# Routed experts on one core: a block table formed with one expert per partition, down weights rounded earlier, and 135 expert blocks written out

## The diff under test

`NBLK` becomes 135. In `last_step`, `blocks_of_experts` works on 8 partitions, one per expert, and PE forms the running sums over experts (`count_blocks`) and the table's two lines (`look_up`, a sum over the 8 partitions of zeros and ones, 135 columns) with matmuls in fp32. `finish_table` moves from behind `hidden` of n = 5 to behind `hidden_low` of n = 3 and has two operations. Of the down weights DVE rounds parts 0 and 1 itself ahead of `rows_low(0)`, subtracting each at once; ACT rounds only part 2, ahead of `rows_high(0)`. The loops of PE, ACT and DVE are written out, and PE loads one expert number per block, for the block that follows, behind `block_gate_up`. The counts of steps, waits and tiles follow.

```diff
-NBLK = BLOCKS + 1
+NBLK = BLOCKS
...
-        def first_blocks():
+        def blocks_of_experts():
...
-            link(ending, e.tensor_copy(counts[:, :], SM[0][:, 0:E]))
-            link(ending, e.tensor_scalar(cum_i[:, :], counts[:, :], float(P - 1), None, ALU.add))
+            link(ending, e.tensor_scalar(cum_i[:, :], count_out, float(P - 1), None, ALU.add))
             link(ending, e.tensor_scalar(cum_i[:, :], cum_i[:, :], P.bit_length() - 1, None, ALU.logical_shift_right))
-            link(ending, e.tensor_copy(nb, cum_i[:, :]))
...
-        def experts_of_blocks():
...
-            link(ending, e.tensor_tensor(work, blk, per_block(incl), ALU.is_ge))
-            e.tensor_reduce(eb, work, AX.X, ALU.add)
...
-        def rows_of_blocks():
...
-            link(ending, e.tensor_tensor(row, work, per_block(rise), ALU.mult))
-            link(ending, e.tensor_reduce(rb, row, AX.X, ALU.add))
+            e.tensor_copy(blocks_own, cum_i[:, :]).then_inc(blocks_known, 1)
+        def experts_reached():
+            dve.wait_ge(counted, 2)
+            e.tensor_copy(blocks_before, before_out)
+            link(ending, e.tensor_tensor(blocks_upto, before_out, blocks_own, ALU.add))
+            e.tensor_scalar(reached_by[:, 0, :], block_no, blocks_before, None, ALU.is_ge)
+            e.tensor_scalar(reached_by[:, 1, :], block_no, blocks_upto, None, ALU.is_ge)
+            e.scalar_tensor_tensor(row_start, blocks_before, -float(P), region_of, ALU.mult, ALU.add)
+            link(ending, e.tensor_scalar(spare_end, blocks_upto, -float(P), float(E * REGION), ALU.mult, ALU.add))
+            link(ending, e.tensor_tensor(spare_end, spare_end, is_last, ALU.mult))
+            e.tensor_tensor(row_end, spare_end, row_start, ALU.subtract).then_inc(blocks_known, 1)
...
         def finish_table():
-            link(ending, e.scalar_tensor_tensor(rb, numbers[:, 0:NBLK], float(P), rb, ALU.mult, ALU.add))
-            link(ending, e.tensor_scalar(rb, rb, excl[0:1, 0:1], None, ALU.add))
...
-            e.tensor_copy(table[:, 0, :], rb)
-            e.tensor_copy(table[:, 1, :], eb).then_inc(table_ready, 1)
+            dve.wait_ge(counted, 3)
+            e.scalar_tensor_tensor(table[:, 0, :], block_no[0:1, :], float(P), row_out, ALU.mult, ALU.add)
+            e.tensor_copy(table[:, 1, :], expert_out).then_inc(table_ready, 1)
...
-            for n, part in ((2, first_blocks), (3, experts_of_blocks), (4, rows_of_blocks), (5, finish_table)):
+            blocks_of_experts()
+            hidden(dve, m, 2, h_f)
+            hidden_low(dve, m, 2, h_f, h_h, h_l)
+            experts_reached()
+            hidden(dve, m, 3, h_f)
+            hidden_low(dve, m, 3, h_f, h_h, h_l)
+            finish_table()
+            for n in (4, 5):
                 hidden(dve, m, n, h_f)
-                part()
                 hidden_low(dve, m, n, h_f, h_h, h_l)
         for m in range(HALF - 1):
...
         def count():
             pe.wait_ge(*small.read(HALF - 1, "lga"))
-            e.matmul(SM[0][:, 0:E], all_ones[:, :], member[:, :], start=True, stop=True).then_inc(counted, 1)
+            e.matmul(count_out, member[:, :], all_ones[:, 0:1], start=True, stop=True).then_inc(counted, 1)
+        def count_blocks():
+            pe.wait_ge(blocks_known, 1)
+            e.matmul(before_out, before[0:E, 0:E], blocks_own, start=True, stop=True).then_inc(counted, 1)
+        def look_up():
+            pe.wait_ge(blocks_known, 2)
+            for out_, begins, ends in ((expert_out, number, number_off), (row_out, row_start, row_end)):
+                e.matmul(out_, begins, reached_by[:, 0, :], start=True, stop=False)
+                op = e.matmul(out_, ends, reached_by[:, 1, :], start=False, stop=True)
+            op.then_inc(counted, 1)
         def last_step(m):
...
                 gate_up(pe, m, n, rT_h, rT_l)
+                if n == 3:
+                    count_blocks()
+                if n == 5:
+                    look_up()
                 shared_down(pe, m, n - 2, h_h, h_l)
...
+        act.wait_ge(down_in, 16 * FCE)
+        act.wait_ge(hl_ready, FCS * HALF)
+        e.activation(wd_h[0:fe[LATE], LATE, :, :], wd_f[0:fe[LATE], LATE, :, :], ACT.Copy).then_inc(down_high, 1)
         rows_high(0, 0)
         rows_high(1, 1)
-        act.wait_ge(down_in, 16 * FCE)
-        act.wait_ge(table_ready, 1)
...
-        for n in range(FCE):
-            e.activation(wd_h[0:fe[n], n, :, :], wd_f[0:fe[n], n, :, :], ACT.Copy).then_inc(down_high, 1)
...
-        with act.Fori(1, NBLK // 2 - 2) as j:
-            for u in range(2):
-                step(2 * j + u + 2, u, j)
...
+        for b in range(NBLK + 1):
             step(b, b % 2)
...
-        rows_low(0, 0)
-        rows_low(1, 1)
-        for n in range(FCE):
-            dve.wait_ge(down_high, n + 1)
-            e.tensor_tensor(wd_l[0:fe[n], n, :, :], wd_f[0:fe[n], n, :, :], wd_h[0:fe[n], n, :, :].bitcast(f32),
-                            ALU.subtract).then_inc(down_low, 1)
...
+        dve.wait_ge(down_in, 16 * FCE)
+        for n in range(LATE):
+            hi, lo, raw_ = down_part(n)
+            if n == 1:
+                dve.wait_ge(stage_split, CHUNKS)
+            link(e.tensor_copy(hi, raw_))
+            e.tensor_tensor(lo, raw_, hi.bitcast(f32), ALU.subtract).then_inc(down_low, 1)
+        rows_low(0, 0)
+        rows_low(1, 1)
+        dve.wait_ge(down_high, 1)
+        hi, lo, raw_ = down_part(LATE)
+        e.tensor_tensor(lo, raw_, hi.bitcast(f32), ALU.subtract).then_inc(down_low, 1)
...
                 scale_weights()
-        with dve.Fori(0, (NBLK - 2 - AHEAD_OF_LOOP) // 2) as j:
-            for u in range(2):
...
-            always = not isinstance(b, int)
-            if always:
-                if m not in chosen:
-                    chosen[m] = expert_of(b)
...
-            if always:
-                if m - 2 not in chosen:
-                    chosen[m - 2] = expert_of(b - 2)
-                elif m < 5:
-                    chosen[m + 1] = expert_of(b + 1)
-                earlier = chosen[m - 2]
...
+        chosen = {0: expert_of(0)}
+        def step(b, u):
+            if b < NBLK:
+                block_gate_up(b, u, chosen[b])
...
+            if b + 1 < NBLK:
+                chosen[b + 1] = expert_of(b + 1)
+            if b + 2 < NBLK:
+                turn_rows(b + 2, u)
+            if 1 <= b <= NBLK:
                 turn_hidden(b - 1, 1 - u)
-            if always or b >= 2:
-                down(b - 2, u, earlier)
...
-        with pe.Fori(0, NBLK // 4 - 1) as j:
-            chosen = {}
-            for m in range(2, 6):
-                step(4 * j + m, m % 2, m, j, chosen)
...
+        for b in range(NBLK + 2):
+            if b == 2:
+                pe.wait_ge(down_low, FCE)
```

More of the change, by code:

```diff
@@ L170, in sandwich_kernel @@
         R = 4
-        assert NBLK % 2 == 0 and CHUNKS == SEQS
+        assert CHUNKS == SEQS
         phase = ExitStack()
@@ L1967, in sandwich_kernel @@
             with shared:
-                work, row = (arena[0:1, k * NBLK * E:(k + 1) * NBLK * E].rearrange("a (b x) -> a b x", x=E) for k in range(2))
                 LAST_CHUNK = 2 * T * D + C * S - 2 * F
-                assert 2 * NBLK * E <= LAST_CHUNK
+                blocks_own, blocks_before, blocks_upto, row_start, spare_end, row_end, is_last = (cum[:, k:k + 1] for k in range(7))
+                block_no, region_of, number, number_off = (
+                    numbers[:, 0:NBLK], numbers[:, NBLK:NBLK + 1], numbers[:, NBLK + 1:NBLK + 2], numbers[:, NBLK + 2:NBLK + 3])
+                count_out, before_out = SM[0][0:E, 0:1], SM[0][0:E, 8:9]
+                expert_out, row_out = SM[0][0:1, 16:16 + NBLK], SM[0][0:1, 256:256 + NBLK]
                 def chunk_of(k):
@@ L2353, in step @@
                             rows_high(b + 2, u)
-                        if not isinstance(b, int) or 1 <= b <= NBLK:
+                        if 1 <= b <= NBLK:
                             hidden_turned(b - 1, 1 - u)
-                        if not isinstance(b, int) or b >= 2:
-                            result(b - 2, u, b // 2 - 1 if isinstance(b, int) else j)
-                    for b in range(4):
-                        step(b, b % 2)
-                    with act.Fori(1, NBLK // 2 - 2) as j:
-                        for u in range(2):
-                            step(2 * j + u + 2, u, j)
@@ L2364, in _ @@
-                    for b in range(NBLK - 2, NBLK + 1):
+                        if b >= 2:
+                            result(b - 2, u)
+                    for b in range(NBLK + 1):
                         step(b, b % 2)
                     again_high(act, 0)
-                    step(NBLK + 1, 1)
+                    step(NBLK + 1, (NBLK + 1) % 2)
                 @block.vector
@@ L2410, in link, with step @@
                         dve.wait_ge(s, value)
+                    dve.wait_ge(down_in, 16 * FCE)
[10 more added lines that the diff above has]
```

(31 more changed lines are left out.)

97 lines of the change are left out of this document (34 added, 63 removed).

## The computation

```
logits = x @ gate_w.T                       # 8192 x 8
top two experts of each token, weights from the sigmoid of their logits, scaled by 2.5
routed = sum over the two of weight * (silu(x @ w_gate[e]) * (x @ w_up[e])) @ w_down[e]
shared = (silu(x @ sw_gate) * (x @ sw_up)) @ sw_down
out    = attention result + routed + shared
```

## Baseline

| what | us |
|---|---|
| median of 3 runs (lowest, highest) | 1870.39 (1868.39, 1872.06) |
| profiled execution, its own time | 1868.33 |
| span of its trace | 1866.6 |
| PE busy in the span | 1748.8 (94%) |
| DVE, ACT, POOL busy | 1262.0 (68%), 996.1 (53%), 931.9 (50%) |
| mean granted clock of PE | 0.977 of full speed |

### Profiler output for the unedited kernel

One profiled execution on the slowest core, in us unless ns is written; L12 is line 12 of the kernel. 1 busy time (PEld: TensorE's weight loads), 2 busy tenths in 40 slices (PEclk: granted clock), 3 DMA queues, 4 the chain that ended last, 5 costly groups with the idle time before them and its releaser, 6 DMA issues.

```text
span 1866.6 us, 41227 instructions
## 1 busy us (share of the span) xinstructions
PE 1748.8 (94%) x13058; PEld 1428.6 (77%) x13059; DVE 1262.0 (68%) x3090; ACT 996.1 (53%) x2316; POOL 931.9 (50%) x1117
## 2 busy tenths in 40 slices
PE   5999999999999999997999996999999999989997
PEld 3666666666666666655898886999999999978886
DVE  7778888888888888776666775433333333358787
ACT  2566666776677766665333334444444444435554
POOL 3455555555555555554478765555555555511101
PEclk9899999999999999998999998999999999999999
DMA  6655556665556566533444322222222222257775
GB/s 120 99 78 89 103 103 121 115 102 105 102 103 97 101 112 115 92 78 119 123 89 99 71 47 58 72 75 83 69 76 72 71 73 73 67 178 197 198 209 101
DMA packets 164308, 189.38 MB, mean 101 GB/s; under 512 B 41953, under 2 KB 122146, under 8 KB 164162
## 3 DMA queue, kind: packets, MB, share of 16 engines
q1 hardware_dynamic: 136786, 142.92, 36.7%
q0 software_dynamic: 25072, 43.67, 9.2%
q10 hardware_dynamic: 2304, 0.93, 0.3%
HBM read 85.00 MB, written 51.53 MB: 73 GB/s over the span
## 4 chain that ended last, share of the span: by engine, by line
PE 70%; DVE 8%; ACT 7%; issue 6%; POOL 4%; SPq 3%; DMA 1%; ACTq 1%; POOLq 0%; DVEq 0%
PE bank L497 5%; PE bank L499 5%; PE bank L498 5%; PE bank L1634 5%; PE bank L2480 5%; PE bank L2482 4%; PE bank L2481 4%; PE bank L1691 4%; PE bank L1656 4%; PE bank L1636 3%; ACT prob L1072 3%; PE bank L1635 3%; PE bank L2501 2%; PE bank L2502 2%; PE bank L1678 2%
## 5 line engine op out<-in xcount | busy, mean ns | idle before, releaser
L924 POOL TENSOR_SCALAR_AFFINE_SELECT prob<-prob 128x512 f32<-128x512 f32 x256 | 162.8, 636 | 379.5 <-ACT prob L1072 379.5
L1072 ACT ACTIVATE prob<-bank 128x512 f32<-128x512 f32 (+1 forms) x512 | 248.8, 539 | 103.6 <-PE bank L1678 100.9
L2380 DVE TENSOR_TENSOR b_h<-b_h,bank 128x352 f32<-128x352 f32 x136 | 70.8, 521 | 297.7 <-ACT b_h L2326 297.7
L2302 POOL DMA_INDIRECT y_scratch<-b_y,names x136 | 134.5, 989 | 187.4 <-ACT b_y L2337 183.5
L1397 DVE COPY_PREDICATED bank<-from_prev,bank 128x512 f32<-128x512 int32 x192 | 133.0, 693 | 96.0 <-PE bank L1656 92.0
L1400 DVE TENSOR_REDUCE row_max<-bank 128x4 f32<-128x512 f32 x256 | 177.3, 693 | 25.8 <-PE bank L1656 18.4
L2480 PE MATMUL bank<-wgu_h,bxT_h 128*128 x544 | 182.6, 336 | 1.4 <-DVE bxT_l L2375 0.9
L2326 ACT ACTIVATE b_h<-bank 128x352 f32<-128x352 f32 x136 | 63.0, 463 | 215.5 <-PE bank L2482 215.5
L2481 PE MATMUL bank<-wgu_l,bxT_h 128*128 x544 | 177.1, 325 | 0.0
L2482 PE MATMUL bank<-wgu_h,bxT_l 128*128 x544 | 177.0, 325 | 0.0
L2296 POOL DMA_INDIRECT bx<-xn_scratch,names x136 | 131.9, 970 | 58.0 <-issue 39.9
(11 more groups left out here) (351 smaller groups left out, 5250.6 us busy)
## 6 DMA issues: line engine op xcount, KB each, us to landing
kS<-qk_h SPq DMA_DIRECT2D x128, 128.0 KB, 3.9
qS<-qk_h SPq DMA_DIRECT2D x128, 128.0 KB, 5.8
f_y<-y_scratch SPq DMA_DIRECT2D x16, 1024.0 KB, 8.8
x_in<-in_L_attn_x_dram SPq DMA_DIRECT2D x16, 512.0 KB, 6.1
kS<-qk_l SPq DMA_DIRECT2D x64, 128.0 KB, 4.9
qS<-qk_l SPq DMA_DIRECT2D x64, 128.0 KB, 6.6
x_res<-in_L_attn_x_dram SPq DMA_DIRECT2D x16, 512.0 KB, 3.9
out_dram<-x_res SPq DMA_DIRECT2D x16, 512.0 KB, 5.0
```

The source lines that it names most:

```text
L924: op = e.affine_select(out=own, in_=own, compare_op=ALU.is_gt, fill=0.0, base=0, pattern=[[0, HG], [1, P]], channel_multiplier=-1)
L1072: e.activation(prob[:, u % SLOTS, 2 * hp:2 * hp + 2, 0:w], src[:, :, 0:w], ACT.Exp, scale=SCALE).then_inc(keyed.frees[hp], 1)
L2302: e.indirect_dma_start(out=y_dram, out_offset=bass.IndirectOffsetOnAxis(ap=b_names[:, b, 1:2], axis=0), in_=b_y[:, b % 2, :], in_offset=No ...
```

## Measured

The edit saved 0.62% of the run time.

The changed kernel takes 1857.02 us (median of 12 runs, 1853.23 to 1863.81); the kernel before, run beside it, 1869.56 (12 runs, 1864.98 to 1875.47). The ratio is 0.9938, with a 95% interval of 0.9926 to 0.9951, so 9 to 14 us are gone. The profiled execution took 1856.32, with a span of 1854.4.

The account below looks back on a forecast made before the run. PE's matmuls, 3.55 us a step, were taken to bound the blocks, SP's names the front. From 1868.33: -3.55 block, -9.4 loads, -1.8 names, +0.7 clock gives 1854.3; with 2.06 for the median 1856.3, range 1852 to 1862.

Parts of the forecast that it names:

- the first rival: Front: DVE and POOL hold each other up by 3.4 us, so the front gives nothing; 1859.1 us, chance 0.17.
- The blocks' part: Expert blocks on PE: one block less, 3.55 us, and fewer loads, 9.4 us, together 12.95 off.
- the front's part: Handover from shared MLP to blocks: names 1.8 us sooner, less 0.7 us lost to PE's clock.
- One block less and equal steps: Expert blocks on PE: one step of 3.55 us saved, and all steps at 3.55, saving 9.4 us.
- Why the steps become equal: PE's sequencer, short by 0.32 us per turn of four blocks, gains at least 0.61 from two loads less.
- The table: Front: block table ready 3.9 us sooner, at some 1125.2; names of blocks 4 to 15 go out 1.3 sooner.
- The names at block 16: Front: SP's names let PE reach `turn_rows(16)` 1.8 us sooner, at 1196.7, with bounds of 0 and 3.
- The clock: PE behind its longer wait ahead of `turn_rows(16)`: half clock costs 0 to 1.7 us, taken as 0.7.
- `gated_hidden(0)` about 7 us before its 1149: Front, DVE: with one subtraction left ahead of it, block 0's gate times up comes about 7 us sooner.
- POOL's split or gathers several us long: Front: a sign that the forecast is wrong, POOL's work running several us long beside DVE's casts.
- One load visible: Blocks on PE: each step still costs 3.60 us, so 3.5 instead of 9.4 comes off; 1862.2, chance 0.08.
- Code fetch: Blocks: PE stands still for 33 fetches of written-out code, 1.4 us each, adding 46 us; 1902, chance 0.06.

Follow-up runs that it names:

- e11: Kernel before, loops kept, with four expert-number loads per turn of PE's loop instead of six: 1858.72 us, ratio 0.9942 to the kernel before.
- e2: Changed kernel, written out, with expert numbers loaded as often and at the same places as before (six per four blocks): 1855.95 us, ratio 0.9943 to the kernel before.
- e3: Changed kernel with the down weights rounded and subtracted as before the change: 1856.24 us, ratio 0.9928 to the kernel before.
- e7: Changed kernel with 22 extra throwaway identity turns on PE ahead of its wait for block 16's rows: 1856.51 us, ratio 0.9939 to the kernel before.
- e8: Changed kernel with the block table formed as before, by DVE in one row: 1858.21 us, ratio 0.9941 to the kernel before.
- e10: Changed kernel with name groups 4-5, 6-15, 16-27, 28-55 and the down weights handled as before the change: 1851.48 us, ratio 0.9925 to the kernel before.
- e14: Second execution of the same kernel as e10, finer name groups and down weights as before: 1850.79 us, ratio 0.9907 to the kernel before.
- e1: Changed kernel with SP's group of names for blocks 16 to 55 cut into 16-27 and 28-55: 1855.09 us, ratio 0.9929 to the kernel before.
- e5: Changed kernel with SP's name groups cut finer, into 4-5, 6-15, 16-27 and 28-55: 1850.65 us, ratio 0.9916 to the kernel before.
- e13: Second execution of the same kernel as e5, finer name groups: 1849.99 us, ratio 0.9910 to the kernel before.

## Afterwards

### Why the prediction was right, and where not

The median of 1857.02 lies 0.7 from the 1856.3 forecast and inside the range. That is closer than the working deserves, and in part luck. From the mark the change is worth 10.6, not 14.05; the first rival's sum, 11.25 off, is nearer. The medians differ by 12.5, 1.9 more than the traces show from the mark on, and the three runs shown before stood 0.8 above the median of twelve. The blocks' part, 12.95 of the 14.05, was right; the front's part, 1.1 off, had the wrong sign.

- *One block less and equal steps, 12.95 off:* right, 12.65. Steps of 3.553 throughout, as said.
- *Why the steps become equal:* half right. Two loads per turn less are enough, as the prediction priced it (e11). But they were not needed: the same six loads written out cost nothing (e2). The step "In the turn's last step (m = 5) no load stands, the sequencer gets ahead, the next step's two loads cost nothing" read a beat of loads where the loop's own register work and jump stood in the same sequencer.
- *The table, 3.9 sooner, 1.3 left at SP's names:* right at both places (3.9 and 1.3). The 1.8 taken in the sum was too much: lists did not land sooner by more than the rows gave.
- *The names at block 16, 1.8 off:* wrong, 0.55. Gathers for block 16 were issued 0.75 sooner from the mark, where those of block 4 had 1.3 in hand. SP's row of 40 names in between took 0.6 longer (1193.48 - 1146.94 = 46.54 against 45.96 from its first name to the gather), and 46.7 to 47.1 in e2, e3, e7 and e8; why stays open.
- *The clock, 0.7 of 0 to 1.7:* this is the step that failed. The wait was 3.14, as forecast ("some 3 us"), and from block 16 to block 17 the half clock behind it cost 2.6. The 0.7 was too small in all four executions that had this wait (2.6, 2.6, 1.6, 1.6), and two lie over the upper bound. In the kernel before, the same two blocks were 4.17 apart, so the change lost 1.96 there; with the names' 0.55 the front is a loss of 1.4 at block 13 where the sum had a gain of 1.1. The trace of before held the evidence: the prediction put the new wait between two rows when it was next to the longer one. And it left out a third, PE's wait of 3.16 ahead of `turn_hidden(0)`, which was followed by half clock as well (columns as in the earlier trace rows):

```profile
1150.85:1153.60 2.75, 2.75 (x9) 2.75 (x10) 0.60 (x2) 0.00 (x0) 2.14 (x3) 0.50 0.66 204
```

- *`gated_hidden(0)` about 7 us before its 1149:* wrong, 38.1 from the mark before, 35.6 after, 0.7 of it by the weights. The cost of the shared port was priced at 1.7 for each cast and then only under a rival. It came at about that size: gathers longer by 1.9 and 1.8, the split by 0.8, a subtraction by 1.4. PE's second turn waited 2.35 for it. The traces show both ends: the gathers are 0.95 to 1.01 in e3, e10 and e14, where DVE works on no weights beside them. This agrees with the rule of the Trainium skill ("SBUF — State Buffer", section "Who interferes with whom") that the prediction quoted. But it is not copies and casts alone that hold a gather: the second one, 1135.98 to 1138.71, ran beside a subtraction only (1135.59 to 1137.88) and took 2.73. "POOL's split or gathers several us long" stood among the prediction's signs of being wrong; they came, and did not decide the time: block 13 stands at 93.8 without them (e3) and at 93.5 with them.
- *The rivals:* the front did give nothing, but by the clock and not by the port. One load visible: no. Code fetch: no, 39 packets and no step that shows one.

The likeliest further gain stood in the prediction's own reading that SP's names end last at the front: by its trace, e1 takes 5.9 us off from the mark by cutting one group, though its median is only 1.9 below the changed kernel's. e5 and e13, cut finer, run at 0.9916 and 0.9910 of the kernel before, the changed kernel at 0.9938 and e1 at 0.9929; from the mark they end where e1 does (739.9 and 738.9 against 739.1), and their intervals meet the changed kernel's, so the runs alone don't prove this gain.

### What to carry to other kernels

When a change makes the steps in front of a transfer faster, and the transfer itself comes no sooner, it makes the wait for that transfer longer; if PE's clock falls behind such a wait, more than the gain can be lost. Here PE turned block 4 2.3 us sooner, and block 17 1.4 later. Look first at how many transfers the wait covers: by the traces, 12 names instead of 40 were worth 5.9 us in the changed kernel and 1.3 in the one before.

A beat in PE's steps that waits for nothing but issue can be the sequencer's budget. Here loads of registers, computed waits and the jump stood in it together; two loads less, or the loop written out, made it fit, and taking away both brought no more.

### What was not expected of the hardware

Twenty-two matmuls whose results are thrown away, inside a wait of PE, made the kernel's next step 2.1 us shorter: PE idled 3.14 without them and 0.81 with them, and the granted clock of 1198 to 1202 was 0.50 and 1.00. An indirect gather on POOL, a mere issue of a transfer, took 2.7 to 3.3 instead of 0.95 while DVE cast or subtracted 128 by 2048 from SBUF to SBUF; a subtraction alone was enough (2.73).
